# Second operands of VectorE in PSUM, and two large additions in 13 pieces, in a four-layer graph network kernel

### What is the reference?

```python
edge_index = jnp.stack([src, dst])
h = jnp.maximum(_layernorm(x, axis=-1), 0.0)
x = x + _L0_gnn_ref(h, edge_index, edge_type_4, ...)   # typed messages, GRU, own layer norm with gamma and beta
h = jnp.maximum(_layernorm(x, axis=-1), 0.0)
x = x + _L1_gnn_ref(h, edge_index, high_atts, diff_atts)   # softmax over the edges of a row
h = jnp.maximum(_layernorm(x, axis=-1), 0.0)
x = x + _L2_gnn_ref(h, edge_weight1, ..., edge_type_64)    # sum of 8 bases by relation
h = jnp.maximum(_layernorm(x, axis=-1), 0.0)
x = x + _L3_gnn_ref(h, W1, b1, W2, b2, W3, b3, edge_index) # three graph convolutions
```

### Which lines change?

Nothing is computed differently but for the sign of one difference. In `tensor_tensor(out, in0, in1, op)` the second tensor operand is `in1`.

- The statistics `st` of the norms in the prologue and the middle stage lie in PSUM (bank 5, `p_a`) in place of SBUF. They are `in1` of L212 and L220.
- In the middle stage gamma, beta and the attention factors are copied to, or written in, PSUM (`factors`, in `p_b`), and are `in1` of L1374, L1375 and L1382.
- The addition L1376 and, in layer 1, L2058 become 13 instructions over 4 windows each, with one semaphore at the end.
- `target_rows` (L722) and `deviations` (L1509) swap their operands. The difference changes its sign, and the exponent on ScalarE takes `scale=-1.0`.
- In each `edges3` the numbers 0 to 127 are copied to a PSUM bank, `numbers`, and `hots` compares with them as `in1`. In layer 1 the bias is copied there too, so VectorE waits for the bias's DMA ahead of both additions.

```diff
@@ prologue
-        st = s.sb("st", [P, 3, NW])
         bank = s.ps("bank", [P, 8, 512])
+        st = bank[:, 5, 0:3 * NW].rearrange("p (a w) -> p a w", a=3)
...
-                                pb[:, :, 0:half], bias[:, :, :].rearrange("p (a t) c -> p a (t c)", a=2), ALU.add).then_inc(q["pb_out"], 1)
+                                bias[:, :, :].rearrange("p (a t) c -> p a (t c)", a=2), pb[:, :, 0:half], ALU.add).then_inc(q["pb_out"], 1)
@@ middle
-        st = s.sb("st", [P, 3, NW])
+        st = p_a[:, 0:3 * NW].rearrange("p (a w) -> p a w", a=3)
+        factors = p_b[:, 0:3 * H].rearrange("p (a h) -> p a h", a=3)
...
-            link(v.tensor_tensor(hid[:, :, :], hid[:, :, :], bcast_mid(gb[:, 0, :], NW), ALU.mult))
-            link(v.tensor_tensor(hid[:, :, :], hid[:, :, :], bcast_mid(gb[:, 1, :], NW), ALU.add))
-            link(v.tensor_tensor(X[:, :, :], X[:, :, :], hid[:, :, :], ALU.add))
+            link(v.tensor_copy(factors[:, 0:2, :], gb[:, :, :]))
+            link(v.tensor_tensor(hid[:, :, :], hid[:, :, :], bcast_mid(factors[:, 0, :], NW), ALU.mult))
+            link(v.tensor_tensor(hid[:, :, :], hid[:, :, :], bcast_mid(factors[:, 1, :], NW), ALU.add))
+            for w0, w1 in FOURS:
+                o = v.tensor_tensor(X[:, w0:w1, :], X[:, w0:w1, :], hid[:, w0:w1, :], ALU.add)
+            link(o)
...
-            link(v.scalar_tensor_tensor(hd[:, 0, :], hd[:, 1, :], -ALPHA, hd[:, 0, :], ALU.mult, ALU.add))
+            link(v.scalar_tensor_tensor(factors[:, 2, :], hd[:, 1, :], -ALPHA, hd[:, 0, :], ALU.mult, ALU.add))
             v.wait_ge(q["rows_tanh"], 1)
-            link(v.tensor_tensor(tmp[:, :, :], rows[:, :, 0:H], bcast_mid(hd[:, 0, :], NW), ALU.mult))
+            link(v.tensor_tensor(tmp[:, :, :], rows[:, :, 0:H], bcast_mid(factors[:, 2, :], NW), ALU.mult))
@@ edges1
-                act.activation(dev[:, slot % 2, :, :], dev[:, slot % 2, :, :], ACT.Exp).then_inc(q["exp_done"], 1)
+                act.activation(dev[:, slot % 2, :, :], dev[:, slot % 2, :, :], ACT.Exp, scale=-1.0).then_inc(q["exp_done"], 1)
...
-                v.tensor_tensor(dev[:, z, :, :], p_v[:, z, :].rearrange("p (g n) -> p g n", g=G), bcast_last(tmax[:, z, :], P),
+                v.tensor_tensor(dev[:, z, :, :], bcast_last(tmax[:, z, :], P), p_v[:, z, :].rearrange("p (g n) -> p g n", g=G),
                                 ALU.subtract).then_inc(q["dev_done"], 1)
@@ edges3
+        numbers = s.ps("numbers", [P, 512])
...
+            v.tensor_copy(numbers[:, 0:P], K["iota"][:, 0:P]).then_inc(q["numbered"], 1)
             if layer == 1:
-                v.tensor_tensor(K["x"][:, :, :], K["x"][:, :, :], K["h"][:, :, :], ALU.add).then_inc(q["rows_added"], 1)
                 v.wait_ge(q["bias_in"], 16)
+                v.tensor_copy(numbers[:, P:P + H], bias[:, :]).then_inc(q["numbered"], 1)
+                for w0, w1 in FOURS:
+                    o = v.tensor_tensor(K["x"][:, w0:w1, :], K["x"][:, w0:w1, :], K["h"][:, w0:w1, :], ALU.add)
+                o.then_inc(q["rows_added"], 1)
                 v.wait_ge(q["rows_added"], 1)
-                v.tensor_tensor(K["x"][:, :, :], K["x"][:, :, :], bcast_mid(bias[:, :], NW), ALU.add).then_inc(q["rows_added"], 1)
+                v.wait_ge(q["numbered"], 2)
+                v.tensor_tensor(K["x"][:, :, :], K["x"][:, :, :], bcast_mid(numbers[:, P:P + H], NW), ALU.add).then_inc(q["rows_added"], 1)
+
+            v.wait_ge(q["numbered"], 2 if layer == 1 else 1)
...
-                v.tensor_tensor(onehot[:, slot % 2, :, :], bcast_mid(K["iota"][:, 0:P], G),
-                                bcast_last(K["pair_key"][:, ds(g * G, G)], P), ALU.is_equal).then_inc(q["onehot_done"], 1)
+                v.tensor_tensor(onehot[:, slot % 2, :, :], bcast_last(K["pair_key"][:, ds(g * G, G)], P),
+                                bcast_mid(numbers[:, 0:P], G), ALU.is_equal).then_inc(q["onehot_done"], 1)
```

More of the change, by code:

```diff
@@ L2014, in edges3 @@
         psum = s.ps("psum", [P, 2, 512])
+        numbers = s.ps("numbers", [P, 512])
         bias = s.sb("bias", [P, H]) if layer == 1 else None
-        q = {n: s.sem(n) for n in ("bias_in", "rows_added", "onehot_done", "product", "added", "tiles_in", "freed", "ready")}
+        q = {n: s.sem(n) for n in ("bias_in", "numbered", "rows_added", "onehot_done", "product", "added", "tiles_in", "freed", "ready")}
         gathered = [K["pool_sems"].pop() for _ in range(R3)]
```

### What does the profiler show before the change?

How to read it: one execution, slowest core, us unless ns; L and a number is a source line. 1 busy time by engine, 2 the same in 40 slices (tenths; PEclk the granted TensorE clock), 3 DMA queues, 4 the chain that set the end, 5 groups by cost and what they waited for, 6 DMA issues and landing times. The chain is left out here.

```text
span 8858.3 us, 139803 instructions
## 1 busy us (share of the span) xinstructions
PE 5186.5 (59%) x33091; PEld 4364.7 (49%) x33091; DVE 5017.0 (57%) x16146; ACT 2419.6 (27%) x7480; POOL 6250.7 (71%) x6393
## 2 busy tenths in 40 slices
PE   7657537899782006555589999834444444444443
PEld 4326427788541005444469999833333333333333
DVE  9988725666665006666668888843333333333334
ACT  0001014445011006767658888700000000000000
POOL 2777777777678767777537777577776777767776
PEclk9977769999676557787699999955555555555555
DMA  1001112222101002222379999722222212121112
GB/s 40 3 6 36 32 37 55 55 55 54 21 8 31 1 12 54 53 53 53 42 293 386 380 382 390 281 55 52 53 53 59 53 52 53 52 59 52 52 52 60
DMA packets 387376, 789.79 MB, mean 89 GB/s; under 512 B 162523, under 2 KB 199197, under 8 KB 386574
## 3 DMA queue, kind: packets, MB, share of 16 engines
q0 software_dynamic: 296832, 702.37, 25.9%
q1 hardware_dynamic: 89806, 81.61, 2.8%
q10 hardware_dynamic: 320, 0.80, 0.0%
HBM read 717.69 MB, written 66.66 MB: 89 GB/s over the span
## 5 line engine op out<-in xcount | busy, mean ns | idle before, releaser
L2045 POOL DMA_INDIRECT edge_rows<-tab,all_slots x2352 | 2259.7, 961 | 876.0 <-issue 715.9
L2095 PE MATMUL edge_psum<-edge_rows,edge_onehot 128*128 x4992 | 1262.8, 435 | 1746.6 <-DVE edge_onehot L2065 1486.3
L2095 PEld LDWEIGHTS edge_psum<-edge_rows,edge_onehot 128*128 128x128 f32 x4992 | 1094.5, 324 | 1914.6 <-issue 1914.5
L2075 DVE TENSOR_TENSOR acc_acc<-acc_acc,edge_psum 128x128 f32 x2496 | 716.1, 287 | 1866.0 <-PE edge_psum L2095 1594.3
L181 POOL DMA_INDIRECT edge_rows<-tab,acc_pair_src x832 | 824.1, 990 | 499.3 <-issue 214.5
L1851 PE MATMUL edge_p_m<-edge_rows,edge_onehot 128*128 128x128 f32 x9984 | 1126.0, 276 | 38.5 <-ACT edge_rows L1783 34.6
L1851 PEld LDWEIGHTS edge_p_m<-edge_rows,edge_onehot 128*128 128x128 f32 x9984 | 1119.8, 192 | 44.7 <-issue 29.0
L523 POOL DMA_INDIRECT slots_d<-all_slots,pro_row_d x782 | 788.8, 1009 | 401.4 <-issue 247.4
L1783 ACT ACTIVATE edge_rows<-edge_rows,edge_coef 128x128 f32<-128x128 f32 x3328 | 995.4, 387 | 162.5 <-DMA edge_rows<-tab,acc_pair_src 162.5
L181 POOL DMA_INDIRECT edge_rows<-tab,edge_slots x832 | 809.8, 973 | 270.3 <-issue 253.2
L1102 POOL DMA_INDIRECT slots_s<-acc_pays,acc_row_s x782 | 805.1, 1030 | 274.6 <-issue 246.5
(11 more groups left out here) (406 smaller groups left out, 9057.0 us busy)
## 6 DMA issues: line engine op xcount, KB each, us to landing
edge_rows<-tab,all_slots POOLq DMA_INDIRECT x2352, 2.5
tab<-tab_o SPq DMA_DIRECT2D x50, 512.0 KB, 2.6
edge_rows<-tab,edge_slots POOLq DMA_INDIRECT x832, 2.6
edge_rows<-tab,acc_pair_src POOLq DMA_INDIRECT x832, 5.8
tab_src<-all_x SPq DMA_DIRECT2D x50, 260.0 KB, 2.0
all_x<-tab_src,all_slots POOLq DMA_INDIRECT x784
slots_d<-all_slots,pro_row_d POOLq DMA_INDIRECT x782
slots_s<-acc_pays,acc_row_s POOLq DMA_INDIRECT x782, 2.1
```

The costliest lines, as they stand in the source:

```text
L2045: pool.indirect_dma_start(out=rows[:, (g % R3) * G + j, :], out_offset=None, in_=D[f"tab3_{layer}"][:, :], in_offset=bass.IndirectOffsetOn ...
L2075: v.tensor_tensor(at, at, psum[:, slot % 2, j * P:(j + 1) * P], ALU.add).then_inc(q["added"], 1)
L2095: m = pe.matmul(psum[:, slot % 2, j * P:(j + 1) * P], onehot[:, slot % 2, j, :], flat(rows[:, ds(values[j], 1), :]), start=True, stop=True)
```

### How long did it take before?

| | us |
|---|---|
| median of 3 runs | 8862.63 |
| lowest, highest | 8857.88, 8871.75 |
| profiled execution, own time | 8860.16 |
| its span | 8858.3 |
| GpSimd busy | 6250.7 (71%), 6393 instructions |
| TensorE busy | 5186.5 (59%) |
| VectorE busy | 5017.0 (57%), 16146 instructions |
| ScalarE busy | 2419.6 (27%) |

### What was predicted before the run?

GpSimd's indirect DMAs were taken to bound the kernel. Gains of 42.6 + 12.2 + 27.6 + 5.7 + 4 = 92 us from the profiled 8860.16 gave 8768; with the median 2.5 us higher, 8770 us, range 8751 to 8796.

### What happened to the run time?

Run time went down by 1.1%.

| | before | changed |
|---|---|---|
| median (5 runs each), us | 8862.64 | 8765.84 |
| lowest, highest | 8857.88, 8871.75 | 8759.19, 8779.16 |
| profiled execution, own time | 8860.16 | 8759.19 |
| span | 8858.3 | 8757.4 |

The ratio is 0.9891, 95% interval 0.9879 to 0.9903: faster by 1.1%, 97 us between the medians and 101 us between the profiled executions. The forecast was 8770 (8751 to 8796).

A forecast was written before the change was run, and what follows sets the result against it.

The forecast's parts named there:

- What bounds: Prologue, middle and edge stages: GpSimd's back-to-back indirect DMAs set the time; freeing them gives at most 159 us.
- Who holds them: VectorE instructions with both tensor operands in SBUF hold an indirect DMA until they end; about 0.8 us of work remains.
- Norms and factors: Second operands moved to PSUM free scatters: 42.6 us in the middle stage, 12.2 us in the prologue.
- L222's rest: Relu after the norms, prologue and middle stage: still costs a scatter 0 to 3.5 us; 2.8 kept in each.
- Key comparison: Layers, L2065: with its second operand in PSUM its holds on the gathers go, 27.6 us.
- The bias addition: Layer 1, L2061: its operand in PSUM frees 5.7 us.
- the late start of VectorE: Layer 1: waiting for the bias starts VectorE about 3 us late, covered by GpSimd's ring of 32 gathers.
- The pieces: Additions L1376 and L2058 in 13 pieces, operands still in SBUF: +4 us taken, ends -2.6 and +8.7.
- The swaps: L722 and L1509: neither held a gather before, so swapping operands gains 0 us and costs nothing.
- Counts in the prediction: Gathers held, over the trace: 29 of 29 starts in L1494, 0 of 11 in L341, 66 of 70 in L2065.
- Holds moving elsewhere: Rival, chance 0.10: holds move to unchanged L271 and L1494; worst case 90 us more, a third of it gives 8800.
- The slower rival: Chance 0.02: in the layers L2065 reads PSUM while TensorE writes it; at 2.3 us each it gives 8881.

The follow-up runs named there:

- extra_sbuf: Changed kernel plus an unneeded second key comparison per group in the three layers, both operands in SBUF: 8836.83 us, ratio 0.9962 to the kernel before.
- others_by_scalar: Changed kernel with the relu folded into the norms' multiplication and the edges1 comparison as four 128-element tensor_scalar: 8756.17 us, ratio 0.9885 to the kernel before.
- keys_turned: Changed kernel with the key comparison's operands the other way round, numbers in PSUM first, keys in SBUF second: 8767.31 us, ratio 0.9885 to the kernel before.
- swaps_only: Kernel before with only the operand swaps in L722 and L1509 and the exponent's scale of -1: 8865.45 us, ratio 1.0001.
- extra_psum: Changed kernel plus the same unneeded key comparison as extra_sbuf, but with its second operand in PSUM: 8771.85 us, ratio 0.9891 to the kernel before.
- pieces_50: Changed kernel with each of the two big additions in 50 pieces of 128 elements, one execution: 8777.75 us.
- relu_folded: Changed kernel with the relu of the two norms (L222) folded into the multiplication before it: 8766.06 us, ratio 0.9883 to the kernel before.

### Why was the prediction right?

- **What bounds** the prologue, the middle stage and the layers: GpSimd's indirect DMAs, free of waits. Shown: 102.2 us less busy time in three stages, 100.9 us less span, and with `extra_sbuf` 67.6 us more of holds gave 65 us more time. For edges1 the prediction says the same, and there it holds only for a few us: in `others_by_scalar` 14 us less of holds gave a stage 6 us shorter and a wait behind TensorE.
- **Who holds them**: both operands in SBUF. Shown by `keys_turned`, `swaps_only` and the pair `extra_sbuf`, `extra_psum`. The statement of the Trainium skill (SBUF — State Buffer, "Who interferes with whom") by which a tensor_tensor would leave descriptor generation alone would have given 8863; the measured 8766 and those four runs speak against it. The statement is marked there as inferred, and the same section also says that a tensor_tensor with both inputs in SBUF contends with GpSimd's reads. These DMAs read their row numbers from SBUF, so the section as a whole does not rule the hold out; the prediction gave only the half that does. Which part of an indirect DMA is held, no run here separates.
- **Norms and factors**: 42.6 us forecast in the middle stage, 41.6 measured alone; prologue 12.2 forecast, 14.6 alone and 15.6 with all. The surplus is in chance hits behind the norm: the holds that end with a comparison L271, counted over the trace, went from 18.3 to 14.2 us, and in the three runs that leave the prologue's norm as before they were anywhere from 14.7 to 20.5. So it is luck, not a gain. L222's rest was put at 2.8 us twice; it was 2.7 (3645 ns) and 3.1 (4033).
- **Key comparison**: 27.6 forecast, 28.9 alone.
- **The bias addition** and the late start of VectorE: 5.7 forecast; all gathers under L2071 at 0.94 us, and no ring wait.
- **The pieces** are the term that was mis-sized: 4 us taken between -2.6 and +8.7, while the holds of 5.6 and 6.1 us came down to 0.84 and 0.48, so 10.4, above even the upper end. The step that was off: I weighed a run of 200-element comparisons, in which one scatter was let in and one not, as if it stood for 512 elements, and let a DMA that gets in lose 0.3 us at each seam, where eight of the eleven DMAs that started under the pieces lost nothing. `pieces_50` shows that this fear is real for shorter pieces; at 512 every DMA was let in at the end of the piece in which it started, if not at once.
- **The swaps**: 0 forecast, 1.0001 measured.
- **Counts in the prediction**: a recount over the same trace by the same rule (starts in the first 0.35 us) gives 31 of 32 held for L1494, not 29 of 29, and 0 of 53 for L341, not 0 of 11. Nothing rests on the difference, but the one exception, and the four of L2065, are of a kind that the last section explains.
- **Holds moving elsewhere** (0.10): edges1 stayed at 810.5. On a small scale it happened in `relu_folded` and, with 8 us, in `others_by_scalar`. The slower rival, VectorE's PSUM reads: L2077 takes 680 ns where L2065 took 686, below.

```profile
L2077 DVE TENSOR_TENSOR edge_onehot<-acc_pair_key,edge_numbers 128x512 f32<-128x512 f32 x624 | 424.4, 680 | 23.0 <-issue 21.4 <-PE edge_psum L2107 1.3
```

The sum was 92 us, the profiled executions differ by 101, and the 9 missing are the pieces' 6 and the prologue's 3, the latter by luck.

### What carries over to other kernels?

Where GpSimd issues indirect DMAs back to back and bounds a stage, look at the spread of their durations: a sharp floor with a long top was VectorE holding them here, and the timeline names the instruction, which ends 0.82 us before the DMA does (0.12 us where the relu L222 stopped a DMA that had started before it or with it). Put either tensor operand in PSUM (a copy of a constant or a row of statistics is enough); where neither can go, cut the instruction into pieces of 256 to 512 elements, not 128 (one trace each at 256 and 128). Where other limits are close, part of what is freed returns as waits: half in edges2, more than half in edges1.

### What did the runs show of the hardware that was not expected?

- The seams: DMAs were let in between 512-element instructions (held by at most 0.54 us) and 256-element ones (0.08 us), but hardly between those of 128 (7.8 and 8.7 us).
- In edges2, with the 16 DMA engines' share at 1.00, 36.6 us less of holds on GpSimd still gave 18 us.
- The hold goes both ways: who comes first makes the other wait. In `extra_sbuf` the spare comparison takes 0.68 us, and a gather that starts 0.04 us after it is held. One that starts 0.03 us after it takes its 0.94 us, and it is the comparison that gets longer:

```profile
7314.76 0.68 DVE L2081 TENSOR_TENSOR edge_spare<-acc_pair_key,all_iota 128x512 f32<-128x512 f32 x1
7314.80 1.46 POOL L2051 DMA_INDIRECT edge_rows<-tab,all_slots  x1 [0.30 <-issue]
...
8354.24 0.76 DVE L2081 TENSOR_TENSOR edge_spare<-acc_pair_key,all_iota 128x512 f32<-128x512 f32 x1
8354.27 0.94 POOL L2051 DMA_INDIRECT edge_rows<-tab,all_slots  x1 [0.30 <-issue]
```

  The four gathers of the kernel before that started in the first 0.35 us of an L2065 and weren't held are of this kind: they start 11 to 19 ns after it, and their comparisons take 733 to 743 ns.
- The same decides under the pieces. Every DMA that passed a run of 512-element pieces without a hold started within 0.03 us of the start of one, and that piece took 0.71 to 0.75 us in place of 0.68. The longer pieces keep the run in step with the DMAs, so that the next one passes too: in `others_by_scalar` six scatters in a row went through (start to start 1.26 us), and the run took 8.01 us. In `relu_folded` three scatters that started 13 to 19 ns after a piece were each held for 0.54 us, and the run took 7.65. The pieces (the last of the 13 has 256 elements) in ns, `relu_folded` first:

```profile
L1380 DVE TENSOR_TENSOR all_x<-all_x,all_h x13: 415/681/691, 2750.3 to 2757.5; 128x512 f32<-128x512 f32 x12, 128x256 f32<-128x256 f32 x1
...
L1380 DVE TENSOR_TENSOR all_x<-all_x,all_h x13: 412/693/744, 2744.5 to 2752.1; 128x512 f32<-128x512 f32 x12, 128x256 f32<-128x256 f32 x1
```

  What decides between the two at the same 13 to 19 ns is open.
- The relu L222, one operand in SBUF, also stops a DMA that is on its way. In every trace, a scatter that had started before L222, or at most 0.03 us after it, ended 0.12 us after L222; one that started 0.25 us or more after it ended 0.83 us after it.
